# The last shared block's down products are added in the next program, and the first tile's combination moves ahead of the last shared activation product

## The diff under test

`combine` of tile 0 is issued on VectorE between the product of part 1 and the product of part 2 (the last) of the shared expert's hidden values, instead of behind the latter. The four `shared_add` leave the experts' program and become VectorE's first instructions in `linear_attention_sums`. TensorE's transposes of block 0 there wait, ahead of the fourth group, until all four banks of down products have been read; that group writes bank 7, which is also the first of those banks.

```diff
@@ experts
-    outer = Ring(k.sem, "last_outer", [7, 0, 1, 2], outer_tasks)
+    outer = k.last_outer = Ring(k.sem, "last_outer", [7, 0, 1, 2], outer_tasks)
@@ experts, VectorE
             for m in range(1, FM):
+                if m == FM - 1:
+                    combine(k, dve, 0)
                 shared_hidden(k, dve, inner, last_block, m, shared, m - 1)
-            for i in range(BT):
+            for i in range(1, BT):
                 combine(k, dve, i)
             normalise(k, dve, 0)
-            for i in range(BT):
-                shared_add(k, dve, outer, last_block, i)
@@ linear_attention_sums, TensorE
                 for j in range(KT):
                     ring.free(pe, ("xT", n, j))
+                    if n == 0 and j == KT - 1:
+                        k.last_outer.all_drained(pe)
                     for i in range(BT):
                         mm = pe.transpose(bank(("xT", n, j))[:, i * P:(i + 1) * P],
@@ linear_attention_sums, VectorE
+            for i in range(BT):
+                shared_add(k, dve, k.last_outer, NB - 1, i)
             dve.wait_ge(s["biases_in"], 16 * 4)
```

## The computation

```python
    out = jnp.einsum('eci,edi->ecd', h, W2)
    y_pairs = out[e, posc] * (w.reshape(-1) * valid)[:, None]
    y = y_pairs.reshape(T, K, D).sum(axis=1)
    gs = jax.nn.silu((xt @ Ws1.T).astype(jnp.float32))
    us = (xt @ Ws3.T).astype(jnp.float32)
    shared = (gs * us).astype(xt.dtype) @ Ws2.T
    return (y + shared).astype(x.dtype).reshape(shape)
...
x = x + _L0_ffn_ref(_layernorm(x, axis=-1), ...)
x = x + _L1_attn_ref(_layernorm(x, axis=-1), ...)   # Q, K, V projections, K^T V, ...
```

## The kernel as it stood

| | |
|---|---|
| time, median of 3 | 1140.91 us (1139.11 to 1141.25) |
| profiled execution | 1143.7 us, span 1141.9 us |
| busy PE (TensorE) | 1039.8 us, 91% of the span |
| busy DVE (VectorE) | 469.5 us, 41% |
| busy ACT (ScalarE) | 260.4 us, 23% |
| busy POOL (GpSimd) | 187.4 us, 16% |
| mean granted TensorE clock | 0.952 of full speed |

### Its profile

One profiled execution on the slowest core, in us unless ns is written; L12 is line 12 of the kernel. 1 busy time (PEld: TensorE's weight loads), 2 busy tenths in 40 slices (PEclk: granted clock), 3 DMA queues, 4 the chain that ended last, 5 costly groups with the idle time before them and its releaser, 6 DMA issues. The chain is left out here.

```text
span 1141.9 us, 10813 instructions
## 1 busy us (share of the span) xinstructions
PE 1039.8 (91%) x3920; PEld 608.9 (53%) x3920; DVE 469.5 (41%) x974; ACT 260.4 (23%) x551; POOL 187.4 (16%) x240
## 2 busy tenths in 40 slices
PE   7799899999999999999979999998877369898998
PEld 3444444644466677777534444444323258675775
DVE  5585755574122222211153333113566935772001
ACT  2225233520002121111202111111113422442000
POOL 2202111005500000000035634310023310000000
PEclk9899899999999999999999999998889579998999
DMA  9700000213556667676233202000384534222440
GB/s 356 289 1 0 1 1 0 92 67 131 191 183 205 213 223 227 204 215 205 83 106 106 74 8 67 0 1 28 62 270 111 148 112 141 89 93 74 148 148 18
DMA packets 52997, 133.93 MB, mean 117 GB/s; under 512 B 5280, under 2 KB 21920, under 8 KB 50256
## 3 DMA queue, kind: packets, MB, share of 16 engines
q1 hardware_dynamic: 42784, 106.43, 29.9%
q0 software_dynamic: 5664, 18.35, 4.8%
q10 hardware_dynamic: 4496, 8.46, 1.9%
HBM read 95.20 MB, written 38.29 MB: 117 GB/s over the span
## 5 line engine op out<-in xcount | busy, mean ns | idle before, releaser
L746 PE MATMUL ps<-arena 128*128 128x256 f32 x640 | 142.6, 382 | 2.4 <-PEq L186 2.4
L746 PEld LDWEIGHTS ps<-arena 128*128 128x128 f32 x640 | 122.5, 192 | 26.5 <-issue 10.1
L2117 PE MATMUL ps<-arena,xnt 128*128 128x256 f32 x448 | 102.2, 387 | 4.2 <-DVE arena L2264 2.8
L2117 PEld LDWEIGHTS ps<-arena,xnt 128*128 128x128 f32 x448 | 86.6, 195 | 19.7 <-issue 5.8
L1162 PE MATMUL ps<-arena 128*128 128x512 f32 (+1 forms) x192 | 86.5, 600 | 0.0
L1274 POOL DMA_INDIRECT arena<-expert_out,small x32 | 34.7, 1083 | 274.3 <-DMA expert_out<-arena 265.3
L1720 PE MATMUL ps<-arena 128*128 128x512 f32 x128 | 65.9, 671 | 15.1 <-DVE rows L1765 15.1
L1231 DVE TENSOR_TENSOR arena<-ps,arena 128x256 f32<-128x256 f32 x32 | 13.6, 425 | 141.2 <-ACT arena L1188 141.2
L746 PE MATMUL ps<-xnt,arena 128*128 128x512 f32 x160 | 69.7, 592 | 0.0
L463 PE MATMUL ps<-arena,xnt 128*128 128x512 f32 x128 | 58.3, 600 | 2.1 <-DVE arena L662 1.9
L455 PE MATMUL ps<-arena 128*128 128x512 f32 x128 | 57.3, 596 | 1.0 <-ACT arena L384 1.0
(11 more groups left out here) (317 smaller groups left out, 1408.6 us busy)
## 6 DMA issues: line engine op xcount, KB each, us to landing
xnt<-in_chunks_dram SPq DMA_DIRECT2D x48, 512.0 KB, 3.4
arena<-in_w_expert_dram SPq DMA_DIRECT2D x16, 1408.0 KB, 6.2
arena<-in_w_expert_dram SPq DMA_DIRECT2D x16, 768.0 KB, 5.2
rows_kept<-rows SPq DMA_DIRECT2D x4, 2052.0 KB, 12.0
expert_in<-arena SPq DMA_DIRECT2D x1, 8192.0 KB, 33.9
arena<-expert_in SPq DMA_DIRECT2D x64, 128.0 KB, 6.4
expert_out<-arena ACTq DMA_DIRECT2D x16, 512.0 KB, 6.5
out_dram<-arena SPq DMA_DIRECT2D x16, 256.0 KB, 2.0
```

The lines of the kernel that those rows point to most:

```text
L746: mm = pe.matmul(out, w[:, j, lo:lo + P], x[:, j, :], start=(j == 0), stop=(j == KT - 1))
L2117: mm = pe.matmul(bank((what, i))[:, hh * SEL:(hh + 1) * SEL], chunk(what, i)[:, j, hh * P:(hh + 1) * P], ht[:, j, :], start=(j == 0), stop ...
```

## Timing with the edit

The kernel now needs 0.67% less time.

The time fell from 1140.69 us to 1132.89 us (medians of five; three of the times before are those given above; before: 1139.11 to 1141.25, after: 1129.82 to 1136.70). That is a ratio of 0.9933, 95% interval 0.9916 to 0.9951, or 7.8 us (5.6 to 9.6). The forecast was 4.9 us less.

The account below looks back on a forecast made before the run. VectorE, not TensorE, was taken to set the time where the change acts; moving one combination (-2.40 us) and four adds (-2.48 us) gave -4.9 us, so 1136.0 us, range 1133.3 to 1138.0.

Parts of the forecast that it names:

- the chain: VectorE's work in TensorE's gap before the next program's transposes: four combinations, normalisation after GpSimd's scale, adds until 597.84 us.
- what bounds the kernel there: Between down products and next transposes: VectorE sets the time, not TensorE, which stands idle from 591.03 to 598.31 us.
- the two pieces: One combination, 2.40 us, moves into VectorE's idle time before the last activation product; four adds, 2.48 us, into the next program.
- everything behind follows as much earlier: Behind the transposes, starting near 593.4 us: all later work moves forward equally, TensorE being busy without a gap.
- the wait for the adds: Ahead of TensorE's fourth group of transposes, about 2.7 us after its start; adds take 2.48 us, wait at most some tenths.
- the range: Whole kernel's time after the change: 1133.3 to 1138.0 us around 1136.0; faster was given 0.92.
- the sum: Whole kernel: combination and adds leaving VectorE's chain, -2.40 - 2.48 = -4.9 us, so 1136.0 us.

## Review

### Why the prediction was wrong: the chain was right, the clock was left out

**The main cause.** The time fell by 7.8 and 7.3 us in two measurements (ratios 0.9933 and 0.9929). In the traces 5.6 us of it lie between the start of the last down products and TensorE's transposes of block 1 (the changed stretch): 57.33 to 57.99 us in four traces before, 57.6 on average, and 51.96 us in both traces after. They are 4.9 us of VectorE work taken off the way to the next program, and 0.7 us net that TensorE gains by keeping its full clock across the shorter idle time. A further 2.3 us, by the averages of these traces, lie in the 500 us behind, where the same work was done with less time at half clock; the part ahead of the changed stretch was 0.8 us longer.

**Right: what bounds the kernel there, and the two pieces.** The prediction said that TensorE stands idle until VectorE is done, and that one combination (2.40 us) and four adds (2.48 us) leave this chain: 4.9 us. From the start of the last down products to the first transposes it took 16.14 us before, in each of four traces, and 11.24 us after, in both: 4.90 us. The combination ended about 1 us later than reckoned, since its gathered rows came later, but still 0.96 us before the last activation product could start.

**Wrong: "everything behind follows as much earlier".** This took TensorE's speed behind the idle time as given. The trace of before held the sign: the 16 transposes behind the idle time took 3.65 us, and the same 16 for block 1, with no idle time ahead of them, 1.91 us:

```profile
639.73 1.91 PE L1416 MATMUL ps<-con,rows 128*128 128x128 f32 x16
```

While TensorE stood still for 7.28 us the granted clock had fallen to 0.50, and the first 3.7 us of work ran at it. With seven dummy products that kept TensorE busy in this idle time, and nothing else changed, the transposes took 1.94 us and the way from them to block 1 39.54 us instead of 41.18 to 41.84: the idle time cost 1.6 to 2.3 us behind its own end. The change cuts the idle time to 2.38 us, and the clock stays at 1.00. Either half of the change alone left 4.8 to 4.9 us idle, and the clock was down behind it; the halves gave 2.7 and 2.6 us in the changed stretch.

**Mis-sized: the wait for the adds, "at most some tenths".** It was reckoned from the transposes at half clock, three quarters of 3.65 us against 2.48 us of adds. At full clock three groups take 1.50 us, and TensorE waits 0.98 us. With the down products in banks that the transposes don't use, the wait was gone and the way from the transposes to block 1 1.17 us shorter (40.72 to 39.55). So the wait eats more than half of the 1.9 us that the clock gives, and 0.7 us remain (41.42 to 40.72). The two errors largely cancel in the changed stretch, 5.6 us against 4.9 forecast, and that is luck.

**Too narrow: the range.** With the 5.6 us of the changed stretch alone the time would have been 1135.1 us, inside the range of 1133.3 to 1138.0; what carried it to 1132.89 are the 2.2 us beyond them. The range's lower end allowed for 2.7 us beyond the sum without a mechanism for it, and only three times of the kernel before were known, within 2.1 us. Single executions of it lay between 1135.5 and 1144.1 us in 29 times on one chip, and their mean granted clock between 0.952 and 0.961, the fast ones at the high end. The part of the program behind the change took 497.9 to 506.5 us in eleven traces of kernels that do the same work there, and followed the time spent at half clock in it (68.7 to 86.5 us), at close to half a microsecond for each.

**What stays open.** The 2.3 us behind the change go with half-clock time (82.7 us on average in four traces before, 77.2 us in two after), but whether the change causes that is not shown. For chance speaks where most of the difference lies: a half-clock stretch some 340 us behind the changed stretch lasts 6.8, 3.4 and 3.4 us in three traces of before and is absent in the fourth, as in both of after. Three of the traces of before also come from another chip than the second of after. Against chance speaks that 5.6 us alone would be a ratio of 0.9951, at the very edge of both intervals (0.9916 to 0.9951 and 0.9909 to 0.9950). The granted clocks of the timed executions say a little more; 2 x (1 - clock) x span is the half-clock time of each. Before it was 99.3 us on average (29 executions) and 101.2 (11), after 90.5 (5) and 90.8 (6). Of these 9 to 10 us less, 6.8 lie in the changed stretch, which is at half clock for 6.8 us in each trace of before and never in those of after; the 2 to 4 us left are lost in a spread from 83 to 100 us between executions of after. With the seven dummy products alone it was 83.1 us (6 executions, 79.0 to 88.5, against 93.2 to 107.4 in 11 of before measured beside them): 11 us less than the changed stretch accounts for. So an edit at this place can move half-clock time elsewhere in the program, and those products brought 5.6 us (0.9946) where the changed stretch itself shows 1.9. Whether this change does so too, no run isolates.

### What to carry to other kernels

When TensorE waits for another engine, price the idle time at its end too: read the granted clock of the first microseconds behind it. If it is 0.50 there, the work behind can get faster as well when the idle time shrinks: here the clock stayed up across 2.4 us and was down behind 4.8 us. Sizes taken from rows at half clock must not be carried over to a kernel in which the clock stays up: a wait that hid behind slow transposes comes to light. Where half-clock stretches differ between executions, compare traces part by part; the changed stretch repeated to within 0.01 us after and 0.7 us before, where whole executions differed by 8 us. And before the forecast, take enough times of the unchanged kernel to know that spread.

### What the runs showed of the hardware

- A product of 128x512 in float32 is two records of the trace and 0.87 us of TensorE at full clock (15 dummy products added behind the down products: 30 records, 13.04 us), not the 0.43 us of one record.
- The price of a fallen clock varies a little from execution to execution: 41.18 to 41.84 us from the transposes behind the idle time to those of block 1 in four traces of before, against 39.54 us where TensorE had been kept busy. The Trainium skill, "TensorE: Matmul & The Clock Gate", Part 1, calls the number of slow products at a kernel's start run-variable; at this restart in mid-kernel the four traces vary likewise.
